# Graph convolutions that keep features stationary and stream the edge counts by column chunks

**Trace summary.** The page is one execution under the profiler, slowest core; times in us unless marked ns, Lnnn a source line. Parts: engine busy times, 40 slices in busy tenths (PEclk is TensorE's granted clock), DMA queues, the critical chain, the costliest instruction groups (busy, mean ns, idle before and its releaser), DMA issues.

```text
span 2412.6 us, 37749 instructions
## 1 busy us (share of the span) xinstructions
PE 2237.6 (93%) x13710; PEld 1935.2 (80%) x13710; DVE 1455.4 (60%) x2699; ACT 997.2 (41%) x1817; POOL 392.7 (16%) x331
## 2 busy tenths in 40 slices
PE   5999999979779999998999999899999999999998
PEld 5999999758458888786888887688888778888876
DVE  8788887556356555635655564555565555556552
ACT  1111111132355544554644455454455545445551
POOL 2000000020050000165000014510001352000132
PEclk9999999986679999999999999999999999999999
DMA  0000000100100000010000001000000010000002
GB/s 3 1 0 0 0 0 0 36 33 1 44 26 19 17 7 11 14 36 24 19 13 9 13 14 36 24 19 9 9 18 14 25 34 14 9 13 17 14 23 94
DMA packets 52215, 42.87 MB, mean 18 GB/s; under 512 B 12898, under 2 KB 38556, under 8 KB 52105
## 3 DMA queue, kind: packets, MB, share of 16 engines
q1 hardware_dynamic: 50937, 40.47, 5.7%
q10 hardware_dynamic: 1168, 0.98, 0.2%
HBM read 36.32 MB, written 5.12 MB: 17 GB/s over the span
## 4 chain that ended last, share of the span: by engine, by line
PE 52%; DVE 9%; issue 4%; ACT 4%; DMA 2%; POOL 1%; DVEq 0%; SPq 0%; POOLq 0%; ACTq 0%
PE slot_A L1455 7%; PE slot_A L1456 7%; PE slot_A L1457 7%; PE slot_B L1455 4%; PE slot_B L1456 4%; PE slot_B L1457 4%; PE slot_U L1531 3%; PE slot_U L1455 3%; PE slot_T L1531 2%; PE slot_U L1456 2%; PE slot_U L1457 2%; DVE c_probsTl L1152 2%; PE slot_T L1455 2%; ACT c_probsTh L1314 2%; PE slot_T L1456 2%
## 5 line engine op out<-in xcount | busy, mean ns | idle before, releaser
L1306 ACT ACTIVATE c_probs<-c_probs,c_neg_max 125x1250 f32<-125x1250 f32 x160 | 213.9, 1337 | 135.3 <-DVE c_neg_max L1143 135.3
L181 PE MATMUL count_ps<-onehot_dst,logc 125*125 125x313 bf16 x1600 | 219.2, 298 | 29.1 <-DVE onehot_dst L143 25.7
L181 PEld LDWEIGHTS count_ps<-onehot_dst,logc 125*125 125x125 bf16 x1600 | 217.4, 137 | 30.6 <-issue 25.7
L181 PE MATMUL count_ps<-onehot_dst,onehot_b 125*125 125x313 bf16 x1600 | 217.6, 297 | 0.0
L181 PEld LDWEIGHTS count_ps<-onehot_dst,onehot_b 125*125 125x125 bf16 x1600 | 216.8, 136 | 0.0
L194 ACT ACTIVATE x<-count_ps 125x313 int32<-125x313 f32 x100 | 43.2, 432 | 373.1 <-PE count_ps L181 267.1
L157 DVE TENSOR_TENSOR counts<-counts,x 125x1250 f32<-125x1250 f32 x100 | 146.1, 1461 | 3.4
L1455 PE MATMUL slot_U<-c_probsTh,c_vh 125*128 125x250 f32 x480 | 138.9, 289 | 4.0 <-DVE c_probsTl L1162 3.8
L1138 DVE CUSTOM_DVE_ANT_0 c_probs<-slot_B,logc 125x1250 f32<-125x1250 f32 x80 | 116.7, 1459 | 33.7 <-PE slot_B L1457 31.3
L1456 PE MATMUL slot_U<-c_probsTl,c_vh 125*128 125x250 f32 x480 | 134.7, 281 | 0.0
L1457 PE MATMUL slot_U<-c_probsTh,c_vl 125*128 125x250 f32 x480 | 133.9, 279 | 0.0
(11 more groups left out here) (279 smaller groups left out, 6033.1 us busy)
## 6 DMA issues: line engine op xcount, KB each, us to landing
c_stage<-in_L_gnn_m_w_dram SPq DMA_DIRECT2D x32, 256.0 KB, 2.6
c_stage<-in_L_gnn_wq_dram SPq DMA_DIRECT2D x16, 256.0 KB, 2.8
c_stage<-in_L_gnn_wk_dram SPq DMA_DIRECT2D x16, 256.0 KB, 2.8
c_stage<-in_L_gnn_wv_dram SPq DMA_DIRECT2D x16, 256.0 KB, 2.8
c_stage<-in_L_gnn_wo_dram SPq DMA_DIRECT2D x16, 256.0 KB, 2.6
xb<-in_x_dram SPq DMA_DIRECT2D x10, 250.0 KB
x_keep<-xb SPq DMA_DIRECT2D x10, 250.0 KB
logc<-x_keep SPq DMA_DIRECT2D x1, 2500.0 KB
```

The source lines that it names most:

```text
L181: last = pe.matmul(ps[0:R, k % 4, c, 0:n], ohs[half][:, t, m * R:(m + 1) * R], ohd[:, half, t, at:at + n], start=(t == 0), stop=(t == GT - 1))
L1306: act.activation(probs[:, i % 2, :], probs[:, i % 2, :], ACT.Exp, bias=neg_max[:, i:i + 1], scale=QSCALE, accum_out=row_sum[:, i:i + 1]).t ...
```

**Old kernel.**

| what | us |
|---|---|
| median of 3 runs | 2412.28 |
| the profiled execution, span | 2412.6 |
| counting: start of the span to the first instruction of the second stage | 469.25 |
| graph convolutions: from there to the last x tile (652.8) and the first instruction of the transformer (660.5) | 191 |
| transformer: the rest | 1752 |

**Reference program.**

```python
h = relu(layernorm(x))                      # x: 1250 x 512, f32
# graph convolution over 20000 edges (src, dst) and one self loop per node; A[s, d] counts edges s -> d
deg  = 1 + number of edges that end in the node
dinv = deg ** -0.5
h = relu(dinv * (A.T + I) @ (dinv * (h @ W1.T)) + b1)      # 128 wide
z =      dinv * (A.T + I) @ (dinv * (h @ W2.T)) + b2       #  64 wide
y = relu(z @ Wd1.T + bd1)                   # 128 wide
y = relu(y @ Wd2.T + bd2)                   # 256 wide
x = x + y @ Wd3.T + bd3                     # 512 wide
x = x + transformer(relu(layernorm(x)))     # 4 blocks, attention over the same edges, masked by log A
```

**Modification.**

- Each source one-hot has a column of ones behind its 1250 columns. The last tile's product has 126 rows, and row 125 of `counts[:, 9, :]` is the number of edges that end in each node. Two small sets of products (`pick`, with a one in row 125) turn it into a column per tile and into 128 equal rows, of which ScalarE takes the root and VectorE the reciprocal.
- x is loaded and normalized during the counting: ScalarE takes the sums and the squares, with its dead outputs in a PSUM bank that the fourth count product waits for, and GpSimd scales the rows.
- In both convolutions the scaled features `g` are stationary and the counts move, in chunks of 500, 500 and 250 columns; the self loop is a product with the identity. The aggregate comes out transposed. VectorE multiplies a chunk by `dinv_rows`, and ScalarE adds the bias.
- GpSimd takes the maximum of counts and 1 for the logarithm; VectorE did. The weights' loads go to SyncE's queue. The later layers go chunk by chunk.

```diff
 def count_edges(...):
-        onehot_b = sb("onehot_b", [R, GT, N], BF16)
+        onehot_b = sb("onehot_b", [R, GT, PITCH], BF16)          # PITCH = N + 2
+        spare = ps[0:R, 3, :, :]
...
             @block.sync
+                for i in range(NT):
+                    sp.dma_start(h(i), x_in.rearrange("(t p) d -> p t d", p=R)[:, i, :]).then_inc(x_loaded, 16)
             @block.gpsimd
+                for half in range(2):
+                    pool.memset(ohs[half][:, :, N:N + 1], 1.0).then_inc(ones_column, 1)
...
+                pool.wait_ge(scales, 2)
+                for i in range(NT):
+                    pool.tensor_scalar(h(i), h(i), rstd[:, i:i + 1], shift[:, i:i + 1], ALU.mult, ALU.add)\
+                        .then_inc(scaled, 1)
+                    pool.wait_ge(scaled, i + 1)
+                    pool.tensor_scalar(h(i), h(i), 0.0, None, ALU.max)
             @block.vector
                 onehots(0, 0, 0)
                 onehots(1, GT, 0)
+                v.wait_ge(roots, 1)
+                v.reciprocal(rstd[:, :], rstd[:, :]).then_inc(scales, 1)
+                v.wait_ge(scales, 1)
+                v.tensor_tensor(shift[:, :], neg_mean[:, :], rstd[:, :], ALU.mult).then_inc(scales, 1)
             @block.tensor
+                            if k == 3:
+                                pe.wait_ge(squares, NT)
-                                    last = pe.matmul(ps[0:R, k % 4, c, 0:n], ohs[half][:, t, m * R:(m + 1) * R],
+                                    last = pe.matmul(ps[0:rows(m), k % 4, c, 0:n], ohs[half][:, t, m * R:m * R + rows(m)],
             @block.scalar
+                act.wait_ge(x_loaded, 16 * NT)
+                for i in range(NT):
...
+                    act.activation(spare[:, i % 2, :], h(i), ACT.Copy, accum_out=row_sum[:, i:i + 1]).then_inc(sums, 1)
+                act.activation(neg_mean[:, :], row_sum[:, :], ACT.Copy, scale=-1.0 / D).then_inc(means, 1)
+                for i in range(NT):
...
+                    act.activation(spare[:, i % 2, :], h(i), ACT.Square, bias=neg_mean[:, i:i + 1],
+                                   accum_out=row_sq[:, i:i + 1]).then_inc(squares, 1)
+                act.activation(rstd[:, :], row_sq[:, :], ACT.Sqrt, bias=eps_col, scale=1.0 / D).then_inc(roots, 1)
                 with act.Fori(0, GROUPS // 2) as p:

 def gcn_layer(...):
             @block.gpsimd
+                    pool.tensor_scalar(logc[:, i, :], counts[0:R, i, :], 1.0, None, ALU.max).then_inc(log_in, 1)
             @block.vector
+                v.reciprocal(dinv[:, :], dinv[:, :]).then_inc(dinv_ready, 1)
+                ...                                               # odd tiles of hT out of PSUM
+                v.reciprocal(dinv_rows[:, :], dinv_rows[:, :]).then_inc(dinv_ready, 1)
+                for i in range(NT):
+                    scale_row("hw1", i, g1, HID)
+                cond["turns_taken"](v)
+                cond["angles_left"](v)
+                scale_chunk("agg1", 0, rT, HID)
+                masks(0, 2)
+                scale_chunk("agg1", 1, rT, HID)
+                for i in range(4):
+                    scale_row("hw2", i, g2, LAT)
+                scale_chunk("agg1", 2, rT, HID)
+                for i in range(4, NT):
+                    scale_row("hw2", i, g2, LAT)
+                cond["silu"](v)
+                masks(2, 4)
+                scale_chunk("agg2", 0, zT, LAT)
+                masks(4, 8)
+                scale_chunk("agg2", 1, zT, LAT)
+                masks(8, 9)
+                scale_chunk("agg2", 2, zT, LAT)
+                masks(9, 10)
+                cond["halves"](v)
             @block.scalar
+                ...                       # roots of the degrees, even tiles of hT, turned weights, 10 logarithms
+                finish_chunk("agg1", 0, rT, ACT.Relu, b1c[:, 0:1], r_ready)
+                ...
             @block.tensor
-                for c, (at, n) in enumerate(CHUNKS):
                     for s in range(NT):
-                        last = pe.matmul(psd[0:1, c, 0:n], ones[:, :], counts[:, s, at:at + n], ...)
+                for i in range(NT):
+                    last = pe.matmul(bank_a(("deg", 0))[0:R, i:i + 1], counts[:, NT - 1, i * R:(i + 1) * R],
+                                     pick[:, 0:1], start=True, stop=True)
+                for c, (at, m) in enumerate(AGG):                 # AGG = [(0, 4), (4, 4), (8, 2)]
+                    pe.matmul(bank_a(("dinv", c))[:, 0:m * R], pick, counts[:, NT - 1, cols(c)], ...)
-                def neighbours(job, g, width):
-                    for i in range(NT):
                         for s in range(NT):
-                            last = pe.matmul(psd[0:R, k % 4, 0:width], counts[:, s, i * R:(i + 1) * R],
-                                             g[:, s, :], start=(s == 0), stop=(s == NT - 1))
+                def neighbours(job, c, g, width):
+                    for s in range(NT):
+                        last = pe.matmul(ps[0:width, 0:m * R], g[:, s, :], counts[0:R, s, cols(c)],
+                                         start=(s == 0), stop=False)
+                    for s in range(at, at + m):
+                        last = pe.matmul(ps[0:width, (s - at) * R:(s - at + 1) * R], g[:, s, :], ident[0:R, 0:R],
+                                         start=False, stop=(s == at + m - 1))
-                def transposes(job, t, width, ready): ...
...
+                neighbours("agg1", 0, g1, HID)
+                neighbours("agg1", 1, g1, HID)
+                hw2(range(0, 4))
+                neighbours("agg1", 2, g1, HID)
+                cond["first_product"](pe, free_a)
+                hw2(range(4, 8))
+                hw2(range(8, NT))
+                neighbours("agg2", 0, g2, LAT)
+                neighbours("agg2", 1, g2, LAT)
+                y1(0)
+                cond["second_product"](pe, free_a)
+                neighbours("agg2", 2, g2, LAT)
+                y1(1); y2(0); y1(2); y2(1); y3(0); y2(2); y3(1); y3(2)
```

More of the change, by code:

```diff
@@ L57 @@
 CHUNKS = [(0, 512), (512, 512), (1024, N - 1024)]
+PITCH = N + 2
+DEG = R
+AGG = [(0, 4), (4, 4), (8, 2)]
 def broadcast_rows(row_ap, rows):
@@ L102, in count_edges, with rows @@
         split = [(0, H1), (H1, HALF - H1)]
+        row_sum, row_sq, neg_mean, rstd, shift = (moments[:, k, :] for k in range(5))
+        x_loaded, ones_column, zeroed, ident_in = sem("x_loaded"), sem("ones_column"), sem("zeroed"), sem("ident_in")
+        eps_in, sums, means, squares = sem("eps_in"), sem("ln_sums"), sem("ln_means"), sem("ln_squares_in")
+        roots, scales, scaled = sem("ln_roots"), sem("ln_scales"), sem("ln_scaled")
+        spare = ps[0:R, 3, :, :]
+        def rows(m):
+            return R + 1 if m == NT - 1 else R
         with nc.Block() as block:
@@ L172, in _ @@
             def _(pe):
+                pe.wait_ge(ones_column, 2)
                 with pe.Fori(0, GROUPS // 2) as p:
@@ L266, in link, with turns_taken @@
         v.wait_ge(step, steps[0])
-    def angles(v):
+    def turns_taken(v):
         v.wait_ge(consts, 6)
@@ L329, in halves, with places @@
                                     condh[0:32, :].bitcast(F32), ALU.subtract))
-    return {"load": load, "constants": constants, "ones_row": ones_row, "angles": angles, "sine": sine,
+    return {"load": load, "constants": constants, "ones_row": ones_row, "turns_taken": turns_taken, "angles_left": angles_left, "sine": sine,
             "first_product": first_product, "second_product": second_product,
             "sigmoid_parts": sigmoid_parts, "silu": silu, "with_bias": with_bias, "halves": halves}
+def places(order):
+    return {name: at for at, name in enumerate(order)}
 def gcn_layer(nc, noise, noise_params, condh, x_in, w1, b1, w2, b2, wd1, bd1, wd2, bd2, wd3, bd3,
-              x_keep, x, counts, logc, ident):
+              x_keep, x, counts, logc, ident, pick, h, eps_col):
     HID, LAT, DEC = w1.shape[0], w2.shape[0], wd2.shape[0]
@@ L391, in gcn_layer @@
[L391 to L400, removed]
+        A = places([("deg", 0)] + [("dinv", c) for c in range(3)] + [("hT", i) for i in range(0, NT, 2)]
+                   + [("w", n) for n in range(4 + MC)] + [("z", c) for c in range(3)] + [("y1", 0)]
+                   + [("c", c) for c in range(3)] + [("y1", 1)] + [("y2", 0, m) for m in range(MC)] + [("y1", 2)]
+                   + [("y2", c, m) for c in (1, 2) for m in range(MC)])
@@ new lines, in gcn_layer, with bank_a, bank_d, cols @@
+        G = places([("hT", i) for i in range(1, NT, 2)] + [("hw1", i) for i in range(NT)]
+                   + [("agg1", 0), ("agg1", 1)] + [("hw2", i) for i in range(4)] + [("agg1", 2)]
+                   + [("hw2", i) for i in range(4, NT)] + [("agg2", c) for c in range(3)]
+                   + [("y3", i) for i in range(NT)])
+        def bank_a(job):
+            return psa[:, A[job] % 4, :]
+        def bank_d(job):
+            return psd[:, G[job] % 4, :]
+        def cols(c):
```

(162 more changed lines are left out.)

280 lines of the change are left out of this document (109 added, 171 removed).

**Effect.** Run time went down by 2.5%.

The kernel after takes 2353.57 us (median of 4 runs, 2352.66 to 2354.51) beside 2413.34 us before (4 runs): a ratio of 0.9751, 95% interval 0.9736 to 0.9766, or 59.8 us less. The profiled execution has a span of 2351.6 us.

| stretch | before | after | degrees and norm put back |
|---|---|---|---|
| counting, to the second stage's first instruction | 469.25 | 471.34 | 472.51 |
| from there to the first rows of layer one | 51.73 | 14.23 | 48.42 |
| to the first aggregation | 13.99 | 13.78 | 13.38 |
| to the second aggregation | 37.87 | 36.14 | 28.48 |
| to the first product of the last layer | 58.50 | 34.47 | 36.13 |

What follows compares the result with a forecast made beforehand. TensorE was taken to bound counting, and a chain through TensorE, loads and VectorE the graph convolutions. Savings of 28 + 7 + 19 + 5 + 12 - 9 = 62 us gave 2350 us, range 2328 to 2378.

Steps and rivals of the forecast that it cites:

- The front, forecast 28 us: Ahead of layer one's first rows: 52 us before, an estimated 24 us after the change, so 28 us saved.
- VectorE's order: VectorE's reciprocal, angles and masks ahead of chunk scalings may take some of the gain back; no size given.
- The first aggregation, forecast 7 us: First graph convolution: 24.9 us plus a 5.2 us wait before, about 23 us with counts moving, so 7 us saved.
- its share of 5 us for transposes: Both convolutions: transposes of the aggregates go, about 5 us saved.
- its 0.43 us for a record: Aggregations: a record of at most 512 columns each 0.43 us at full clock, two to a matmul, about 23 us a layer.
- The second aggregation, forecast 19 us: Second graph convolution: 42.3 us at a granted clock of 0.50 before; 19 us saved if the clock stays up.
- 12 us for the overlap behind it: Layers behind the aggregations overlap by chunks, for some 12 us saved.
- if longer moving tiles keep the clock up: Second aggregation: the condition on which its saving of 19 us rests.
- Counting, forecast 9 us lost: Counting stage: 9 us of TensorE's time charged for taking in x and its norm.
- The forecast wait for the borrowed PSUM bank: Counting: ScalarE's twenty passes hold the bank that the fourth count product needs at about 39 us until about 47 us.
- GpSimd's norm: Counting: it runs beside VectorE's additions, which have slack; no cost set.
- The way to a slower kernel: Clock at half through the new stage, aggregations 92 us together, GpSimd holding VectorE back in counting: near 2425 us; slower: chance 0.03.

**Why the prediction was right, and where its terms were off.**

The forecast was 2350 us and a gain of 62 us; the kernel took 2353.57 us, 59.8 us less. The main causes of the gain are two. The degrees and the norm left the head of the convolution stage, where they stood as two chains beside each other: with both put back the kernel took 2380.2 us, 26.6 us more. And the second aggregation no longer runs at half the clock: it took 42.3 us before at a granted clock of 0.50, and after the change its two chunks of 500 columns took 8.6 us each at 1.00. That the total came so near is luck in part: the front and the counting stage came out 9.5 and 6.9 us better than forecast, and the two aggregations with the layers behind them 21.5 us worse.

*The front, forecast 28 us, measured 37.5 us.* The mechanism was right, the size was not: 24 us were set for what the change leaves before the first rows, and it takes 14.2 us (7.7 us to the first transpose of h, the rest for transposes and weights, which come at TensorE's pace). Put back alone, the degree products over all counts cost 11.8 us (2365.3 us) and the late norm 21.6 us (2375.1 us), together 26.6 us and not 33.4 us. In the timelines the first rows come 16.6 us later with the degree products put back, 31.9 us later with the late norm, and 34.2 us later with both: most of one hides behind the other.

*The rows of layer one, not in the forecast.* From their start to the first aggregation they take 13.8 us where they took 14.0, although a product of the noise embedding (2.3 us) left this stretch. VectorE's order does take some back here, as the prediction warned: its reciprocal of 7.95 us stands ahead of the first scalings, TensorE waits 3.2 us for it, and the granted clock averages 0.76 in the 6.9 us behind that wait.

*The first aggregation, forecast 7 us and its share of 5 us for transposes, measured 1.7 us.* This step failed. It priced TensorE's columns, and the chunks of 500 columns came at that price (8.55 us for ten products; its 0.43 us for a record is how the records of 512 columns follow each other in the degree products, while the row it quotes mixes them with records of 226), but VectorE could not deliver: the angles of the noise embedding took 14.7 us where they need 10.0, beside GpSimd's 33.9 us of maxima, for which the prediction set no price in this stage; two masks behind them (steps that mask the logarithm where a pair has no edge) took 7.9 us beside GpSimd's additions, where two masks alone take 4.8. TensorE waited 5.1 us and then ran its last chunk in 7.2 us instead of 4.4, in a stretch at a mean clock of 0.74.

The runs that put the degrees, the norm or both back, and so have a later front, tell the maxima from the additions. With the degrees alone put back, the maxima are over before the angles start: the angles take 10.0 us, the masks still 7.9 us beside the additions, TensorE waits 0.4 us, the last chunk takes 4.4 us and the stretch between the two aggregations 28.5 us instead of 36.1. So the angles beside the maxima cost the 7.7 us: 4.7 us of wait, 2.8 us in the last chunk at a lower clock, and 0.2 us elsewhere. These runs move the whole front; no run moved the maxima alone.

The additions cost next to nothing there, but they spoil the obvious remedy. With the first two masks moved behind the second chunk the kernel stayed at 2353.0 us, because the additions then held one mask for 10.5 us. Without these additions too, that mask took 0.80 us, the stretch 28.2 us, and the kernel 2346.3 us.

*The second aggregation, forecast 19 us, with 12 us for the overlap behind it and the rest of the transposes: measured 24.0 us from its start to the last layer.* The condition "if longer moving tiles keep the clock up" held. For the aggregation itself the clock is enough, without the new layout: the kernel before with 128 instead of 64 columns moved per product, the added ones unused, ran it in 24.9 us and took 2397.8 us, 15.6 us less. The new layout's products take 17.1 + 6.0 us, and 2.6 us for the self loop, 25.7 us in place of 42.3: 16.6 us saved. Its last chunk started at a granted clock of 0.50 and took 6.0 us, where it took 4.4 us in the run with the degrees alone put back.

The layers behind the aggregation gave 7.4 us where 12 us and half of the transposes, some 14 us, were set, without a sum for the 12. They now also hold a product of the noise embedding, 2.3 us, that stood earlier before. VectorE scaled the first chunk 7.5 us after TensorE had it complete (552.4 and 544.9 us), behind its reciprocal (7.95 us) and two masks, but TensorE had the second chunk to stream meanwhile and waited 0.8 us in all up to the last layer; the rest of the shortfall stays open. The last layer then loses 4.2 us, which the forecast left out: in it VectorE waits 3.8 us for ScalarE's first root, which comes behind its last drains and a table load.

*Counting, forecast 9 us lost, measured 2.1 us.* The forecast wait for the borrowed PSUM bank did not happen. x landed at 24.6 us, not 27, and the term for ScalarE's passes was too large: they come each 0.6 to 0.7 us, their accumulator reads included, not 0.8 or more, and the last ended at 39.5 us, not 47. GpSimd's norm cost nothing, as forecast: from the first count product to the end of the stage it is 443.6 us, and 443.5 before. What was lost came ahead of the first product: VectorE's cast took 9.2 us instead of 1.3 beside GpSimd's memsets, and TensorE started 2.0 us later. That is not the change's alone: in eight profiles the cast took 9.2 to 9.4 us in four, and the first product came at 27.7 us, and 0.4 to 1.3 us in the other four, with the product at 25.6 to 25.8 us; one of the latter has the counting code of the change.

*The way to a slower kernel,* half the clock through the whole stage, did not come, and its 2425 us had no sum: the clock was 1.00 in the four chunks of 500 columns. It was 0.56 among the small degree products at the stage's head, and lower than 1.00 behind the two waits for VectorE and at the start of the second aggregation's last chunk.

The Trainium skill, page "SBUF — State Buffer", section "SBUF: two separate sides", says that GpSimd shares a port pair under an exclusive lock with VectorE operations in a 2-port mode, or with two SBUF inputs beside a GpSimd operation that reads SBUF: whichever starts first has it for its whole instruction, and the other "fully blocks". The trace agrees in kind: a mask of 0.8 us took 10.5 us beside GpSimd's additions. In length it goes further, since the mask was out until the last of ten additions, and not for one of them; why it got in between none of them is not shown, nor why in the kernel after such a mask beside the same additions took only 1.75 us. No row shows the mode of an operation.

**What to carry to other kernels.**

Read the granted clock of a stretch before its columns: a stage that is busy in every record can still be at half the clock, and a run that only widens the moving tiles shows whether a rewrite is needed. When two chains end a stage's front side by side, taking out one is worth less than it looks; price both together. And when work goes to GpSimd because it is idle, look which VectorE instructions will lie beside it: here one rose from 0.8 to 10.5 us. What counts is which of them TensorE waits for: the stretched angles cost 7.7 us, masks stretched from 4.8 to 7.9 us behind them cost 0.4 us once the angles were short.

**What the runs showed of the hardware.**

- A VectorE operation on 125x1250 f32 with one SBUF input took 0.80 us alone and 10.51 us beside ten GpSimd additions. A cast of 125x320 beside ten GpSimd memsets took either 0.42 to 1.32 us or 9.16 to 9.42 us, in two kernels with the same counting code 9.17 and 0.42. In the kernel after, the same kind of mask took 1.75 us beside the additions (and 1.23 us beside a GpSimd memset and select), and GpSimd's additions 1.56 us each instead of 1.26.
- The granted clock stayed at 0.50 through 42 us in which TensorE's records left no gap, and rose to 1.00 within the same 200 products when each moved 128 columns instead of 64.
- VectorE's reciprocal of 1250 elements took 7.95 us on 16 partitions and on 128.
